# Strassen's block products for the last FFN product of a two-layer transformer kernel, and four ternary weight blocks moved to a later stage

## The chip, the cores and the metric

The kernel runs on the 8 cores of one Trainium2 chip. Every core takes one batch element (2048 tokens of 1024 numbers) and all the weights; the cores exchange nothing. The metric is the device time of the slowest core, in microseconds (us). Below, PE is the matrix engine, DVE the vector engine, ACT the scalar engine, POOL the general one and SP the engine whose queue issues most transfers.

## The reference

Two layers, each of the form x + attention(xn) + ffn(xn), with xn the layer norm of x. Only the second layer's FFN matters here:

```python
def _quantize(W):
    gamma = jnp.mean(jnp.abs(W))
    return jnp.clip(jnp.round(W / (gamma + EPS)), -1.0, 1.0)
...
h = jax.nn.relu(jnp.einsum('bsd,fd->bsf', x, _quantize(W1)) + b1)
out = jnp.einsum('bsf,df->bsd', h, _quantize(W2)) + b2
```

W1 is 4096 x 1024 and W2 is 1024 x 4096. Their quantised values are -1, 0 and 1 ("ternary"), which 8-bit floats hold exactly. Layer 0 is an attention with decaying weights and an FFN of one 4-bit matrix with a low-rank term; layer 1's attention is of the same linear kind.

## The kernel before

Each engine has a queue written out by hand: `pe.do`, `dve.do`, `act.do` and the like append an instruction with the tokens it must wait for, and an engine runs its list strictly in that order. A wait of one instruction therefore holds up all that is behind it. PSUM has 8 banks of 128 x 512, handed out in turn by `take()`; a group of matmuls that adds up in one bank waits on its first matmul for `freed[b]`, the last reader of that bank.

The tokens are cut in 4 tiles of 512 (index `j`), each of 4 chunks of 128 (index `c`, or `m` within the tile). After the layer-0 preparation the loop at L812 goes over the tiles, and in each tile PE does: `scores0` (layer-0 scores, masked by DVE at L630 with masks that DVE at L612 and ACT at L615 or L617 make two groups ahead), `out0` for 4 chunks (L673, layer 0's output, 8 matmuls with the FFN matrix and then one per 128 tokens of scores, in each of two halves), with `turn1` behind it (eight transposes of a normalised chunk, L306, and a copy to the tile `XN`, L321, on DVE), `gproj` for the next tile, `vproj` for 4 chunks (evicted by ACT, L336), `scores1` (evicted by DVE, L713 and L716) and `pv1` for 4 chunks (L731 on DVE adds the result to the residual, and POOL's queue stores it to `res_d`). In the last tile there is no `gproj`, and the turn of chunk 15 stands in front of `vproj(14)` (L852).

Between these groups `quant(n)` puts weight work in the queues. A unit is one block of 128 x 1024 weights: SP loads it (512 KB), DVE compares it with the two thresholds (L774, then L780) and writes an 8-bit ternary block. 64 units are needed: 0 to 31 for W1, 32 to 63 for W2. A block's second DVE instruction is queued behind the next block's first. Before, tile 2 asks for 4 units in `vproj`, 6 in `scores1` and 6 in `pv1` (L873: 2, 2, 1, 1), tile 3 for 8 in `vproj` (L858), 8 in `scores1` and 12 in `pv1` (L875), and the rest are asked for by `quant(21)` at L926, behind the first FFN group. The stores and loads of SP stand in one queue.

Then the second layer's FFN runs tile by tile (L922). `ffn1(j, fc)`, for the 32 blocks `fc` of the hidden layer, does 8 matmuls and a relu on ACT (L894) that writes `hid(fc)`, 512 columns of the tile `V` in bf16. `out1(c)`, for the 4 chunks, does two groups (halves of the 1024 outputs) of 32 matmuls: hidden block as the stationary operand, ternary W2 block `w2q(fc, ..)` as the moving one. DVE adds each bank to the residual (L916), and SP stores the chunk as 512 KB (L920). So the FFN is 4 times 256 matmuls of `ffn1` and 256 of `out1`:

```python
tok = group(b, [(hid(fc)[:, 128 * m:128 * m + 128], w2q(fc, hf * 512, 512),
                 h_tok[fc], w2_tok[fc]) for fc in range(NF)])
```

`res_load(c)` brings the residual of chunk c back from `res_d` into one of six buffers, and waits for the store of the chunk that had the buffer before.

Of the kernel before, what the change touches and what calls it, by code (L numbers as in the profile page):

```python
# [14 lines left out]
D = 1024  # L15
# [69 lines left out]
def build_nc():  # L85
# [36 lines left out]
    def chan(name):  # L122
        return Chan(nc, ctx, name)
# [89 lines left out]

    freed, take = ps_ring()

    def group(b, pairs, osl=None, before=None, firsts=None):

        n = len(pairs)
        tok = None
        for k, pr in enumerate(pairs):  # L220
            lhs, rhs = pr[0], pr[1]
            toks = list(pr[2:])
            if k == 0:
                toks += [freed[b]]
                if before is not None:
                    toks += list(before)
            o = pb[b][:, :] if osl is None else pb[b][:, 0:osl]
            fn = (lambda t, o=o, lhs=lhs, rhs=rhs, f=(k == 0), l=(k == n - 1):
                  t.matmul(o, lhs, rhs, start=f, stop=l))  # L229
            if k == n - 1:  # L230
                tok = pe.do(fn, *toks)
            else:
                pe.quiet(fn, *toks)
        return tok
# [461 lines left out]
    def turn1():  # L696
        c, h, tn = ln1_open.pop(0)
        bt = ln_turn(h, tn)
        xn_tok[c] = ln_land(bt, c, dve)


    def scores1(j):
# [109 lines left out]
    for j in range(NT):  # L812
        for k in scores0(j):
            if j == 0 and 6 <= k < 14:
                lora(k - 6, 0)
                lora(k - 6, 1)
            if j > 0 and k % 2 == 1:
                stat_unit()
        if j == 0:
            for u in range(4):  # L820
                stat_load(u)
            for c in range(6):
                resid_load(c)
            for c in range(4):
                resid_bias(c)
        for m in range(4):
            c = 4 * j + m
            t_o0[c] = out0(c)
            if m > 0:
                turn1()  # L830
            if m == 0 and j > 0 and j < 3:
                resid_load(c + 4)
                resid_load(c + 5)
            if m == 2 and j < 3:
                resid_bias(4 * j + 4)
                resid_bias(4 * j + 5)
            stat_unit(3)
            if c == 9:
                thr_sums()
        if j + 1 < NT:  # L840
            for ec, t_g in gproj(j + 1):
                if ec % 2 == 1:
                    stat_unit()
            turn1()
        if j == 2:
            thr_scale()
            for k in range(4):
                stage_free[k] = st_used[k]
        t_v1 = None
        for m in range(4):  # L850
            if j == 3 and m == 2:
                turn1()  # L852
            t_v1 = vproj(4 * j + m, Wp, wp_tok)
            stat_unit()
            if j == 2:
                quant(1, t_g)
            if j == 3:
                quant(2, t_o0[15])  # L858
        for i in scores1(j):
            if i % 2 == 1:  # L860
                stat_unit()
                if j == 2:
                    quant(1, t_g)
                if j == 3:
                    for k in range(4):
                        stage_free[4 + k] = stage_free[4 + k] or t_v1
                    quant(1, t_o0[15])
        for m in range(4):
            c = 4 * j + m
            pv1(c)  # L870
            stat_unit()
            if j == 2:
                quant(2 if m < 2 else 1, t_g)  # L873
            if j == 3:
                quant(3, t_o0[15])  # L875
            if m in (1, 2) and j < 3:
                resid_load(c + 5)
            if m == 3 and j < 3:
                resid_bias(4 * j + 6)
                resid_bias(4 * j + 7)  # L880
# [16 lines left out]
        h_tok[fc] = t  # L897

    r_tok = [None] * NCH
    ch_out = [chan(f"out{k}") for k in range(6)]  # L900
    ch_yl = [chan(f"yl{k}") for k in range(6)]
    out_tok = [None] * NCH

    def res_load(c):
        fr = out_tok[c - 6] if c >= 6 else None
        r_tok[c] = ch_yl[c % 6].dma(sp, rbuf[c], bass.AP(res_d.tensor, c * 128 * D, [[D, 128], [1, D]]),
                                    fr, y_tok[c], *(y_tok[10:] if c < 6 else ()))

    def out1(c):
        m = c % 4  # L910
        buf = rbuf[c]
        for hf in range(2):
# [4 lines left out]
                buf[:, hf * 512:hf * 512 + 512], pb[b][:, :], buf[:, hf * 512:hf * 512 + 512], ALU.add),  # L917
                tok, r_tok[c])
            freed[b] = t
        out_tok[c] = ch_out[c % 6].dma(sp, bass.AP(out.tensor, c * 128 * D, [[D, 128], [1, D]]), buf, t)  # L920

    for j in range(NT):  # L922
        for fc in range(NF):
            ffn1(j, fc)
            if j == 0 and fc == 0:
                quant(21)  # L926
                for c in range(6):
                    res_load(c)
        for m in range(4):
            c = 4 * j + m  # L930
            out1(c)
            if c + 6 < NCH:
                res_load(c + 6)

    sp.prog.append((tuple(out_tok[10:]), lambda e: None, None, 0))

    with nc.Block() as blk:
        @blk.tensor
# [91 lines left out]
```

How the kernel before makes its waits and increments, by code:

```python
    def emit(self, eng):  # L55
        seen = {}
        for after, fn, sem, inc in self.prog:
            for tok in after:
                if tok is None:
                    continue
                s, v = tok
                if seen.get(s.name, 0) < v:
                    seen[s.name] = v
                    eng.wait_ge(s, v)
            inst = fn(eng)
            if inst is not None and inc:
                inst.then_inc(sem, inc)
```

## Time and profile before

| | |
|---|---|
| median of 3 runs | 1042.32 us (1042.05 to 1043.18) |
| the profiled execution's own time | 1042.14 us |
| its span, first to last instruction, slowest core | 1040.1 us |
| spans of the 8 cores | 1034.2 to 1040.1 us |
| PE busy in the span | 1009.9 us, 97% |
| DVE, ACT, POOL busy | 384.7, 314.8 and 112.5 us |

The profile is one execution. Its span lies 2.0 us below its time: what is around the first and last instruction. Busy shares are means over stages that differ, so the rows further down are read by stage. "L229 PE" is a matmul of the helper `group`; a row names the tiles it writes and reads, as `pb<-R,V` for a group that reads the ternary W2 blocks (in R) and the hidden tile (in V). The granted clock is the share of the full TensorE clock (2.4 GHz) that the chip let through.

### The profile page before, as it was taken

The numbers are of one execution on the slowest core, as the hardware profiler recorded it, in microseconds if no ns is written. First come the engines' busy times: TensorE is split into PE (matmuls) and PEld (weight loads), VectorE is DVE, ScalarE is ACT, GpSimd is POOL, SyncE is SP. The second block draws the span as 40 slices with busy tenths as digits, with TensorE's granted clock in tenths as the row PEclk, the third lists the DMA queues.
The fourth block names the chain that finished last, engine by engine and source line by source line (L and its number), as shares of the span: only waits on it lengthen the run. The fifth ranks groups of instructions, "written<-read, shape, count | busy, mean of one in ns | idle before, by whom it ended". The sixth has DMA issues, their size and how long they took to land.

```text
span 1040.1 us, 13147 instructions; the slowest of 8 cores (1034.2 to 1040.1 us)
## 1 busy us (share of the span) xinstructions
PE 1009.9 (97%) x4912; PEld 466.3 (45%) x4912; DVE 384.7 (37%) x581; ACT 314.8 (30%) x545; POOL 112.5 (11%) x101
## 2 busy tenths in 40 slices
PE   4899999999999999999889999999999999999998
PEld 1445444344444444445334444444444444444443
DVE  0587025634154235468689997010001000100011
ACT  0566433425764744310120044003310232013300
POOL 3200000054023303501320000000000000000000
PEclk9999999999999999999899999999999999999999
DMA  9999451075896782327345988121011100200010
GB/s 139 214 232 228 69 162 46 1 223 168 230 293 220 223 263 82 122 88 223 116 116 168 295 268 266 41 81 41 0 41 62 61 1 1 81 40 1 1 41 40
DMA packets 39343, 129.72 MB, mean 125 GB/s; under 512 B 4306, under 2 KB 4690, under 8 KB 39282
## 3 DMA queue, kind: packets, MB, share of 16 engines
q1 hardware_dynamic: 27730, 99.37, 31.3%
q0 software_dynamic: 11264, 29.43, 12.6%
q8 instruction: 40, 0.66, 0.2%
q14 instruction: 21, 0.17, 0.1%
q10 hardware_dynamic: 288, 0.10, 0.0%
HBM read 124.75 MB, written 16.78 MB: 136 GB/s over the span
## 4 chain that ended last, share of the span: by engine, by line
PE 86%; DMA 7%; DVE 4%; issue 2%; POOL 1%; ACT 0%; SPq 0%; DVEq 0%; ACTq 0%; POOLq 0%
PE pb L229 73%; PE pb L673 11%; DMA R<-WoT 2%; DMA R<-kern 2%; DVE R L780 1%; PE pb L306 1%; DMA P<-Wd 1%; DMA R<-W1T 1%; DMA XR<-x 1%; POOL R L81 1%; DVE R L523 0%; PE pb L530 0%; DVE R L524 0%; SPq L81 0%; DMA col<-bnc 0%
## 5 line engine op out<-in xcount | busy, mean ns | idle before, releaser
L229 PE MATMUL pb<-XN,R 128*128 128x512 bf16 x1280 | 277.6, 379 | 0.0
L229 PE MATMUL pb<-R,V 128*128 128x512 fp8e4 x1024 | 221.7, 379 | 0.0
L894 ACT ACTIVATE V<-pb,smallS 128x512 bf16<-128x512 f32 x128 | 88.0, 687 | 349.0 <-PE pb L229 349.0
L229 PEld LDWEIGHTS pb<-XN,R 128*128 128x128 fp8e4 (+1 forms) x1280 | 125.1, 98 | 150.3
L916 DVE TENSOR_TENSOR R<-pb,R 128x512 f32<-128x512 f32 x32 | 22.1, 692 | 369.2 <-PE pb L229 369.2
L229 PEld LDWEIGHTS pb<-R,V 128*128 128x128 bf16 x1024 | 100.2, 98 | 120.8
L229 PE MATMUL pb<-R,XN 128*128 128x512 bf16 (+3 forms) x576 | 118.9, 361 | 0.5 <-ACT R L336 0.5
L229 PEld LDWEIGHTS pb<-R,XN 128*128 128x128 bf16 x576 | 53.8, 98 | 58.2 <-issue 4.2
L577 ACT ACTIVATE R<-R 128x1024 f32<-128x1024 f32 x64 | 67.2, 1051 | 14.2 <-DMA R<-W1T 10.0
L229 PE MATMUL pb<-R 128*128 128x512 bf16 x320 | 69.6, 379 | 0.8 <-ACT R L331 0.8
L673 PE MATMUL pb<-V,P 128*128 128x512 bf16 x272 | 65.4, 383 | 3.5 <-DVE P L630 3.3
L229 PE MATMUL pb<-XR,XN 128*128 128x512 bf16 x256 | 57.8, 386 | 4.8 <-DVE XN L321 4.8
L673 PE MATMUL pb<-R,XN 128*128 128x512 bf16 x256 | 62.2, 387 | 0.0
L229 PE MATMUL pb<-XN 128*128 128x512 bf16 (+3 forms) x320 | 59.5, 347 | 0.0
L229 PE MATMUL pb<-V,P 128*128 128x512 bf16 x272 | 59.4, 379 | 0.0
L229 PEld LDWEIGHTS pb<-R 128*128 128x128 bf16 x320 | 31.2, 98 | 38.5 <-issue 1.2
L336 ACT CAST V<-pb 128x512 bf16<-128x512 f32 x64 | 36.2, 590 | 35.9 <-PE pb L229 35.3
L692 POOL TENSOR_TENSOR R<-R,b2r 128x1024 f32<-128x1024 f32 x16 | 38.6, 2410 | 65.6 <-ACT R L691 62.5
L229 PEld LDWEIGHTS pb<-XN 128*128 128x128 bf16 x320 | 30.3, 98 | 29.8
L673 PEld LDWEIGHTS pb<-V,P 128*128 128x128 bf16 x272 | 26.8, 99 | 37.4 <-issue 6.3
L649 POOL TENSOR_TENSOR R<-R 128x1024 f32<-128x1024 f32 x16 | 38.7, 2430 | 31.2 <-DMA R<-x 31.2
L681 DVE TENSOR_TENSOR R<-pb,R 128x512 f32<-128x512 f32 x32 | 21.8, 688 | 52.5 <-PE pb L673 41.2
(95 smaller groups left out, 684.2 us busy)
## 6 DMA issues: line engine op xcount, KB each, us to landing
R<-W1T SPq DMA_DIRECT2D x64, 512.0 KB, 5.3
R<-W2T SPq DMA_DIRECT2D x44, 512.0 KB, 5.3
XR<-W2T SPq DMA_DIRECT2D x20, 512.0 KB, 5.6
XR<-x SPq DMA_DIRECT2D x16, 512.0 KB, 8.7
R<-x POOLq DMA_DIRECT2D x16, 512.0 KB, 10.5
res_d<-R POOLq DMA_DIRECT2D x16, 512.0 KB, 7.3
R<-res_d SPq DMA_DIRECT2D x16, 512.0 KB, 3.5
out<-R SPq DMA_DIRECT2D x16, 512.0 KB, 2.7
```

The lines of the kernel that those rows point to most:

```text
L81: q.prog.append((after, lambda e: e.dma_start(dst, src, **kw), self.sem, 16))
L229: t.matmul(o, lhs, rhs, start=f, stop=l))
L306: fn = (lambda p, dc=dc: p.transpose(pbB[b][:, dc * 128:(dc + 1) * 128], o[:, dc * 128:(dc + 1) * 128], ident[:, :]))
L336: t = act.do(lambda s: s.copy(o, pb[b][:, 0:n]), tok, *after)
L577: st_used[k] = act.do(lambda s, k=k, u=u: s.activation(st_slot[k], st_slot[k], AF.Abs, accum_out=wsum[:, u:u + 1]), st_land[u], t_ldb[2])
L649: xb_tok[c] = pool.do(lambda g: g.tensor_add(rbuf[c], rbuf[c], b0r), xl_tok[c], t_b0)
L673: t.matmul(pb[bs[hf]][:, :], lhs, rhs, start=f, stop=l))
L681: t = dve.do(lambda v, hf=hf: v.tensor_tensor(buf[:, hf * 512:hf * 512 + 512], pb[bs[hf]][:, :], buf[:, hf * 512:hf * 512 + 512], ALU.add) ...
L692: b2_tok[c] = pool.do(lambda g: g.tensor_add(buf, buf, b2r[:, :]), tr, t_b2)
L780: tb = dve.do(lambda v: v.scalar_tensor_tensor(dst, stage[s], thr[:, e:e + 1], A8s[a], ALU.is_gt, ALU.subtract, saturate=False), ta, *after)
L894: t = act.do(lambda s: s.activation(hid(fc), pb[b][:, :], AF.Relu, bias=small[:, S_B1 + fc:S_B1 + fc + 1]), tok)
L916: t = dve.do(lambda v, hf=hf, b=b: v.tensor_tensor(buf[:, hf * 512:hf * 512 + 512], pb[b][:, :], buf[:, hf * 512:hf * 512 + 512], ALU.add) ...
```

## The change

1. In tiles 1, 2 and 3 `out1` gives way to `pair(c)`: two chunks of 128 tokens by the two halves of 4096 hidden values, times the two hidden halves by two output halves of W2, computed with seven block products of 16 matmuls each (112) in the place of eight (128). Five of the seven take a difference of hidden blocks as the stationary operand (`diff`, one DVE instruction of 128 x 2048 bf16), and five take a sum or difference of ternary blocks as the moving one (`w2_sum`, 20 DVE instructions of 128 x 2048 in 8-bit floats, 12 of them in tile 0's output stage and 8 behind `ffn1(1, 0)`). Each product is added to or taken from one or two quarters of the residual (`gather`, 12 DVE instructions of 128 x 512 for a pair, where `out1` has 4 for two chunks).
2. Tile 2's `pv1` asks for 1, 1, 1, 1 units of `quant`, tile 3's `vproj` for 1, 1, 2, 2, and the FFN's first call for 25 instead of 21.
3. Chunk 15's copy to `XN` goes to ACT; the other 15 layer-1 chunks stay on DVE.
4. Stores of the output are 32 of 256 KB instead of 16 of 512 KB.

Two unused arguments of `group` are dropped as well (not shown).

```diff
@@ -696,7 +694,7 @@
     def turn1():
         c, h, tn = ln1_open.pop(0)
         bt = ln_turn(h, tn)
-        xn_tok[c] = ln_land(bt, c, dve)
+        xn_tok[c] = ln_land(bt, c, act if c == 15 else dve)
     def scores1(j):
@@ -855,7 +853,7 @@
             if j == 2:
                 quant(1, t_g)
             if j == 3:
-                quant(2, t_o0[15])
+                quant(1 + m // 2, t_o0[15])
         for i in scores1(j):
             if i % 2 == 1:
                 stat_unit()
@@ -870,7 +868,7 @@
             pv1(c)
             stat_unit()
             if j == 2:
-                quant(2 if m < 2 else 1, t_g)
+                quant(1, t_g)
             if j == 3:
                 quant(3, t_o0[15])
             if m in (1, 2) and j < 3:
@@ -897,16 +895,22 @@
         h_tok[fc] = t
     r_tok = [None] * NCH
-    ch_out = [chan(f"out{k}") for k in range(6)]
+    ch_out = [[chan(f"out{k}{h}") for h in range(2)] for k in range(6)]
     ch_yl = [chan(f"yl{k}") for k in range(6)]
-    out_tok = [None] * NCH
+    out_tok = [()] * NCH
     def res_load(c):
-        fr = out_tok[c - 6] if c >= 6 else None
+        fr = out_tok[c - 6] if c >= 6 else y_tok[10:]
         r_tok[c] = ch_yl[c % 6].dma(sp, rbuf[c], bass.AP(res_d.tensor, c * 128 * D, [[D, 128], [1, D]]),
-                                    fr, y_tok[c], *(y_tok[10:] if c < 6 else ()))
+                                    y_tok[c], *fr)
+    def store(c, hf, tok):
+        out_tok[c] += (ch_out[c % 6][hf].dma(
+            sp, bass.AP(out.tensor, c * 128 * D + 512 * hf, [[D, 128], [1, 512]]),
+            rbuf[c][:, 512 * hf:512 * hf + 512], tok),)
     def out1(c):
         m = c % 4
         buf = rbuf[c]
         for hf in range(2):
@@ -917,22 +921,146 @@
                 buf[:, hf * 512:hf * 512 + 512], pb[b][:, :], buf[:, hf * 512:hf * 512 + 512], ALU.add),
                 tok, r_tok[c])
             freed[b] = t
-        out_tok[c] = ch_out[c % 6].dma(sp, bass.AP(out.tensor, c * 128 * D, [[D, 128], [1, D]]), buf, t)
+            store(c, hf, t)
+        return tok
+    XR8 = XR.ap().bitcast(FP8)
+    w2lo = R8[0].rearrange("p (a c) -> p a c", a=16)
+    w2hi = R8[1].rearrange("p (a c) -> p a c", a=16)
+    def halves(q):
+        f = slice(4 * q, 4 * q + 4)
+        return {"11": w2lo[:, f, 0:512], "12": w2lo[:, f, 512:1024],
+                "21": w2hi[:, f, 0:512], "22": w2hi[:, f, 512:1024]}
+    sums = {"12+22": XR8[:, 0:8192], "21+11": XR8[:, 8192:16384], "11-22": R8[4][:, 8192:16384]}
+    s_tok = {}
+    def w2_sum(name, q, *after):
+        h = halves(q)
+        if name in sums:
+            dst = sums[name].rearrange("p (a c) -> p a c", a=16)[:, 4 * q:4 * q + 4, :]
+        else:
+            dst = h["12" if name == "11+12" else "21"]
+        a, op, b = h[name[0:2]], name[2], h[name[3:5]]
+        s_tok[name, q] = dve.do(lambda v: v.tensor_tensor(
+            dst, a, b, ALU.add if op == "+" else ALU.subtract, saturate=False), w2_tok[31], *after)
+    def w2_blk(name, f):
+        if name in sums:
+            return sums[name][:, f * 512:f * 512 + 512], s_tok[name, f // 4]
+        if name == "11":
+            return w2q(f, 0, 512), None
+        if name == "11+12":
+            return w2q(f, 512, 512), s_tok[name, f // 4]
+        if name == "22":
+            return w2q(16 + f, 512, 512), None
+        return w2q(16 + f, 0, 512), s_tok[name, f // 4]
+    Hv = V.ap().rearrange("p (a c) -> p a c", a=NF)
+    dbuf = {"5": P[:, 0:2048], "2": P[:, 2048:4096], "1": P[:, 4096:6144], "6": P[:, 6144:8192],
+            "7": xnat[:, :]}
+    d_free = {k: None for k in dbuf}
+    d_tok = {}
+    def diff(k, m):
+        t1, t2 = slice(128 * m, 128 * m + 128), slice(128 * m + 128, 128 * m + 256)
+        lo, hi = slice(0, 16), slice(16, 32)
+        x, y = {"5": ((lo, t1), (hi, t1)), "2": ((lo, t2), (hi, t2)), "1": ((lo, t1), (hi, t2)),
+                "6": ((lo, t2), (lo, t1)), "7": ((hi, t1), (hi, t2))}[k]
+        dst = dbuf[k].rearrange("p (a c) -> p a c", a=16)
+        d_tok[k] = dve.do(lambda v: v.tensor_tensor(dst, Hv[:, x[0], x[1]], Hv[:, y[0], y[1]], ALU.subtract),
+                          h_tok[15] if k == "6" else h_tok[31], d_free[k])
+    def pair(c):
+        m = c % 4
+        r = {"11": rbuf[c][:, 0:512], "12": rbuf[c][:, 512:1024],
+             "21": rbuf[c + 1][:, 0:512], "22": rbuf[c + 1][:, 512:1024]}
+        done = {"11": r_tok[c], "12": r_tok[c], "21": r_tok[c + 1], "22": r_tok[c + 1]}
+        def product(k, name):
+            prs = []
+            for f in range(16):
+                blk, bt = w2_blk(name, f)
+                if k == "3":
+                    prs.append((hid(f)[:, 128 * m:128 * m + 128], blk, h_tok[f], bt))
+                elif k == "4":
+                    prs.append((hid(16 + f)[:, 128 * m + 128:128 * m + 256], blk, h_tok[16 + f], bt))
+                else:
+                    prs.append((dbuf[k][:, f * 128:f * 128 + 128], blk, d_tok[k], bt))
+            b = take()
+            tok = group(b, prs)
+            if k in dbuf:
+                d_free[k] = tok
+            return b, tok
+        def gather(bt, *parts):
+            b, tok = bt
+            for blk, op in parts:
+                done[blk] = dve.do(lambda v, blk=blk, op=op: v.tensor_tensor(
+                    r[blk], r[blk] if op == ALU.subtract else pb[b][:, :],
+                    pb[b][:, :] if op == ALU.subtract else r[blk], op), tok, done[blk])
+            freed[b] = done[parts[-1][0]]
+        add, sub = ALU.add, ALU.subtract
+        if m == 0:
+            for k in "52167":
+                diff(k, m)
+        gather(product("3", "12+22"), ("12", add), ("22", add))
+        gather(product("4", "21+11"), ("21", add), ("11", add))
+        gather(product("5", "22"), ("11", add), ("12", sub))
+        store(c, 1, done["12"])
+        if m == 0:
+            diff("5", 2)
+        gather(product("2", "11"), ("21", add), ("22", sub))
+        store(c + 1, 0, done["21"])
+        if m == 0:
+            diff("2", 2)
+        gather(product("1", "11-22"), ("11", add), ("22", add))
+        if m == 0:
+            diff("1", 2)
+        gather(product("6", "11+12"), ("22", add))
+        store(c + 1, 1, done["22"])
+        if m == 0:
+            diff("6", 2)
+        gather(product("7", "21+22"), ("11", add))
+        store(c, 0, done["11"])
+        if m == 0:
+            diff("7", 2)
+    first3 = [(n, q) for n in ("12+22", "21+11", "11-22") for q in range(4)]
+    t_f2 = None
     for j in range(NT):
         for fc in range(NF):
             ffn1(j, fc)
             if j == 0 and fc == 0:
-                quant(21)
+                quant(25)
                 for c in range(6):
                     res_load(c)
-        for m in range(4):
-            c = 4 * j + m
-            out1(c)
-            if c + 6 < NCH:
-                res_load(c + 6)
-    sp.prog.append((tuple(out_tok[10:]), lambda e: None, None, 0))
+            if j == 1 and fc == 0:
+                for n in ("11+12", "21+22"):
+                    for q in range(4):
+                        w2_sum(n, q, t_f2, s_tok["12+22", q], s_tok["21+11", q])
+        if j == 0:
+            for m in range(4):
+                t_f2 = out1(m)
+                for n, q in first3[3 * m:3 * m + 3]:
+                    w2_sum(n, q)
+                res_load(m + 6)
+        else:
+            for u in range(2):
+                c = 4 * j + 2 * u
+                pair(c)
+                for k in range(2):
+                    if c + k + 6 < NCH:
+                        res_load(c + k + 6)
+    sp.prog.append((tuple(t for o in out_tok[10:] for t in o), lambda e: None, None, 0))
     with nc.Block() as blk:
         @blk.tensor
```

## Rows read from the trace of the kernel before

**Rows 1.** The page's head and its part 1, slowest core (core 5).

```profile
span 1040.1 us, 13147 instructions; the slowest of 8 cores (1034.2 to 1040.1 us)
...
PE 1009.9 (97%) x4912; PEld 466.3 (45%) x4912; DVE 384.7 (37%) x581; ACT 314.8 (30%) x545; POOL 112.5 (11%) x101
```

**Rows 2.** Waits of PE on core 5: total us, times, longest.

```profile
PE pb L229 <- DVE XN L321: 4.8, 1, 4.8
PE pb L673 <- DVE P L630: 3.3, 2, 2.7
```

**Rows 3.** Timeline of PE, core 5, tile 3's layer-0 output and vproj: start, us.

```profile
496.59 1.89 PE L673 MATMUL pb<-R,XN 128*128 128x512 bf16 x8
501.22 0.59 PE L673 MATMUL pb<-V,P 128*128 128x512 bf16 x1 [2.74 <-DVE P L630]
502.41 1.77 PE L673 MATMUL pb<-V,P 128*128 128x512 bf16 x3 [0.60 <-DVE P L630]
...
508.57 1.89 PE L673 MATMUL pb<-R,XN 128*128 128x512 bf16 x8
...
530.15 0.61 PE L306 MATMUL pb<-identS,xnat 128*128 128x128 bf16 x8
...
539.01 5.15 PE L229 MATMUL pb<-XR,XN 128*128 128x512 bf16 x16 [4.79 <-DVE XN L321]
544.00 25.23 PE L229 MATMUL pb<-XN 128*128 128x512 bf16 x128
```

**Rows 4.** Timeline of DVE, core 5, from tile 2's pv1 to tile 0's ffn1.

```profile
488.72 0.75 DVE L774 TENSOR_SCALAR A8b<-R,col 128x1024 fp8e4<-128x1024 f32 x1 [2.61 <-DMA R<-W1T]
...
496.98 3.37 DVE L780 SCALAR_TENSOR_TENSOR R<-R,col,A 128x1024 fp8e4<-128x1024 f32 x1
...
538.17 0.69 DVE L321 COPY XN<-pb 128x1024 bf16<-128x1024 bf16 x1
...
597.04 0.74 DVE L774 TENSOR_SCALAR A8b<-XR,col 128x1024 fp8e4<-128x1024 f32 x1
...
644.46 1.28 DVE L780 SCALAR_TENSOR_TENSOR R<-R,col,A8b 128x1024 fp8e4<-128x1024 f32 x1
```

**Rows 5.** Busy time by windows, core 5, the FFN: the granted clock is after POOL.

```profile
594.00:1030.00 436.00, 436.00 (x2022) 197.65 (x2020) 70.22 (x82) 87.97 (x128) 0.53 (x1) 1.00 0.19 65
```

**Rows 6.** Timeline of PE, core 5: tile 0's ffn1 and its output stage.

```profile
594.10 55.42 PE L229 MATMUL pb<-XN,R 128*128 128x512 bf16 x256
649.35 55.42 PE L229 MATMUL pb<-R,V 128*128 128x512 fp8e4 x256
```

**Rows 7.** Groups by line and form, core 5: busy us, mean ns, idle before.

```profile
L894 ACT ACTIVATE V<-pb,smallS 128x512 bf16<-128x512 f32 x128 | 88.0, 687 | 349.0 <-PE pb L229 349.0
...
L916 DVE TENSOR_TENSOR R<-pb,R 128x512 f32<-128x512 f32 x32 | 22.1, 692 | 369.2 <-PE pb L229 369.2
...
L382 DVE SCALAR_TENSOR_TENSOR P<-xnat,P 128x1024 bf16<-128x1024 bf16 x16 | 19.6, 1226 | 2.5 <-DMA P<-Wd 1.0
...
L321 ACT COPY XN<-pb 128x1024 bf16<-128x1024 bf16 x16 | 16.0, 1000 | 0.0
```

**Rows 8.** Busy time by windows, core 5; the granted clock is after POOL.

```profile
500.00:505.00 5.00, 3.05 (x7) 0.91 (x8) 4.01 (x8) 1.15 (x2) 1.61 (x1) 0.62 0.80 307
```

**Rows 9.** The tile out's stores, core 5.

```profile
DMA to landing us min/median/max: 2.6/2.7/2.8
```

**Rows 10.** Transfers by issue: the load of a small table.

```profile
smallS<-small ACTq DMA_DIRECT2D x1, 64.0 KB, 1.8
```

**Rows 11.** The list of all cores: one row.

```profile
core 0: 1037.8 us, clock 0.997
```

**Rows 12.** Waits of PE on core 0: total us, times, longest.

```profile
PE pb L673 <- DVE P L630: 2.6, 3, 1.4
```

**Rows 13.** Timeline of POOL, core 5: a residual add, and its last instruction.

```profile
496.68 2.58 POOL L649 TENSOR_TENSOR R<-R 128x1024 f32<-128x1024 f32 x1 [0.69 <-DMA R<-x]
...
597.66 0.53 POOL L81 DMA_DIRECT2D res_d<-R  x1 [6.63 <-DVE R L731]
```

More of the change, by code:

```diff
@@ L214, in build_nc, with group @@
     freed, take = ps_ring()
-    def group(b, pairs, osl=None, before=None, firsts=None):
+    def group(b, pairs, osl=None):
         n = len(pairs)
@@ L224, in group @@
                 toks += [freed[b]]
-                if before is not None:
-                    toks += list(before)
             o = pb[b][:, :] if osl is None else pb[b][:, 0:osl]
```

## The prediction

> **What bounds the kernel now.** I read the page first: PE is busy for 1009.9 of 1040.1 us [rows 1], so a matmul that is left out is worth its full pace, and little else is, except what makes PE wait. Then the waits of PE. Behind the start of the kernel, which the change doesn't touch, two matter: 4.8 us for the copy of a chunk to XN and 3.3 us for masked scores in P [rows 2]. The timeline places both in tile 3's attention stages [rows 3], and DVE's timeline says why: at 496.98 DVE is in a ternary block, and at 538.17 it makes chunk 15's copy behind four ternary blocks, though the transposes had been done since 530.8 [rows 3, 4]. From 544 to the end PE never waits; in the FFN it runs at granted clock 1.00 [rows 5], and 256 matmuls take 649.35 - 594.10 = 55.25 us, 0.2158 us each, with output groups at the same pace [rows 6].
>
> **Matmuls left out.** A pair takes 7 x 16 = 112 matmuls for 2 x 2 x 32 = 128. Six pairs save 96, at 0.2158: **20.7 us**, all on PE, which is the path. Operand kinds stay (bf16 stationary, 8-bit moving, 512 columns), and shorter groups cost nothing: the 8-matmul groups of ffn1 run at the pace of the 32-matmul ones [rows 6].
>
> **DVE's new work in the FFN.** DVE idled 369.2 us before L916 [rows 7], so the question is only lateness. Neither diff nor sum is in the trace. For 128 x 2048 bf16 with two sources, the nearest row is L382, two bf16 sources and 1024 columns in 1.23 us [rows 7]: that is the lower end, two of them, 2.45, the upper. I take 2.3, near the upper, since the columns double and only the fixed part is saved. For the 8-bit sum the ends are one and two times L780's 1.28 us [rows 4]; I take the upper, 2.56. Now the first pair of a tile, with time 0 at the end of ffn1. The relu's 0.69 us [rows 7] and a signal put the first diff's start at about 0.9; diffs 5, 2, 1, 6, 7 end at 3.2, 5.5, 7.8, 10.1, 12.4. PE does products 3 and 4 first, straight from the hidden tile, 16 x 0.2158 = 3.45 us each, and wants the diffs at 6.9, 10.4, 13.8, 17.3, 20.7. No wait. The gathers then run late (12 of some 0.69, and five diffs for the second pair, 20 us more), so DVE ends the pair's work near 32, when PE has been 8 us in the second pair. Nobody waits for that: the second pair needs its first diff at 31.1, and that one is done before 20; a bank is wanted again only eight groups on, at least 24 us later. The 12 sums in tile 0's output stage are at most 31 us in PE's 55.2, the 8 behind ffn1(1, 0) at most 20.5 in 55.2. Cost 0; without the lead each late microsecond of diff 5 would cost one per tile.
>
> The Trainium skill, VectorE: DVE Perf Modes, section "The perf-mode tier table", gives a bf16 tensor_tensor of 2048 elements double pace, 1224 ns, and names no faster mode for 8-bit data. By that, DVE would be through a pair before PE, and rival C below would have next to no chance; no row here shows this instruction.
>
> **Four units moved.** A unit costs DVE 0.75 + 1.28, with its gap 2.06. Two leave tile 2's pv1, 4.1 us. Their loads also have more time to land, so the wait of 2.61 at 488.72 [rows 4] should shrink. DVE then comes to the mask and the masked scores near 495 to 496 instead of 500.3, and out0(12) wants the first score when its eight leading matmuls end, 496.59 + 1.73 = 498.3. So the first wait goes, 2.74 + 0.60 = **3.3 us**. It also cost clock: 24 matmuls lie between 496.59 and 508.57 [rows 3], 11.98 us, where 24 x 0.2158 is 5.18; less the 3.34 waited, **3.5 us** went because the clock fell towards its lower level behind the wait (0.62 of 2.4 GHz granted in 500 to 505 [rows 8]). I take all of it.
>
> Two more leave vproj's stage of tile 3, and chunk 15's copy goes to ACT, where it takes 1.00 us against 0.69 on DVE [rows 4, 7]. Behind it on ACT are the evictions of vproj(14) and vproj(15); those banks are wanted eight groups later, so 1 us is hidden. PE asks for chunk 15 at 539.01 - 4.79 = 534.2, and the transposes end at 530.15 + 0.61 [rows 3]: 3.4 us for a copy of 1.0. The second wait goes, **4.8 us**, and its slow matmuls too: 16 in 544.00 - 539.01 = 4.99 us, 3.45 at full pace, **1.5 us**. ACT's queue has room: the FFN has not begun, and the residual's scaling for that chunk is done by then.
>
> What is late next: the last W2 block. Before, DVE wrote it at 645.7 [rows 4], and the first output group wants block 31 at 649.35 + 31 x 0.2158 = 656.0, slack 10.3. DVE's four extra units take 4 x 2.06 = 8.2 of it (in pv1 of tile 3 DVE runs some 3 us behind PE both times, 597.04 for chunk 15 against PE's 594.10, so the earlier start moves both alike). Slack left 2.1 us: cost 0, thin.
>
> **The stores.** The last one of 512 KB landed 2.6 to 2.8 us after issue; 64 KB took 1.8 [rows 9, 10]. For 256 KB I take the middle, 2.2: **0.5 us** (bounds 0 to 0.9). The other 31 are issued with PE at work. SP issues 16 more, at the end of its busy time. A residual load stands behind its pair's stores and is wanted a stage later.
>
> **The sum**, against the profiled execution's own time of 1042.14: 20.7 + 3.3 + 3.5 + 4.8 + 1.5 + 0.5 = 34.3, so 1007.8. Another core may end last: core 5 without its two waits and with full clock is 1040.1 - 8.1 - 5.0 = 1027.0; core 0 has 1037.8, less 0.003 of it for its clock 0.997 (3.1), less 2.6 and the same 4.8 [rows 11, 12], 1027.3. With such a spread, and the profiled execution 0.2 below the median of 1042.32, I say **1008.5**.
>
> **Rivals.**
> *A, the first wait stays in part* (0.16). POOL's residual add at 496.68 lies on DVE's 3.37 us block, which takes 1.28 elsewhere [rows 4, 13]. It does not move with DVE, and the masks now run beside it: L612 or a unit could be 2 us late, and the slack to 498.3 is 2 to 3. For: the fourth score needs a mask made two groups before, through ACT as well. If wait and clock stay whole, 6.8 back: 1015.3; a small wait, 1 us: 1009.5.
> *B, W2's last blocks are late* (0.08). Slack 2.1; a transfer wait of 2.61 or a slow DVE instruction of 2.1 more [rows 4] each eats it. Against: POOL stops at 597.66 [rows 13]. With both, 2.6 late, and perhaps 1.5 of clock: 1011 to 1013.
> *C, diffs bind* (0.05). The first pair of each tile waits if a diff takes over 4 us (0.9 + 5d against 20.7) or over 6 for the first. At 5 us: 5.2 in each of three tiles, 1024. For: the same DVE instruction took 2.6 times as long beside POOL; against: POOL is silent in the FFN.
> *D, the clock falls in the new products* (0.04), the other side. The hidden tile is a relu's output, many of its values zero; a difference of two has few zeros, and a sum of ternary blocks fewer. More of the array toggles on all 8 cores at once. PE time there is 6 x 112 x 0.2158 = 145.0 us, and the change loses once 145.0/x - 145.0 is over 34.3, at a clock below 0.81. At 0.62 [rows 8]: 88.9 more, 1097. Against: the whole FFN runs at 1.00, its dense ffn1 groups (a normalised x as the moving operand) too [rows 5].
> The Trainium skill, TensorE: Matmul & The Clock Gate, section "Part 1: The HAM clock gate (the "warmup" mystery)", says that a limit on peak current holds a die at 13/16 once three cores run dense matmuls, depending on the data. By that the new products would lose 33.5 us and the time would be 1042. The trace disagrees: all eight cores are dense in the FFN and core 5 shows 1.00 [rows 5].
> *E, the second wait stays* (0.03), since ACT is held up: 6.3 back, 1015. The change doing less than it says would look like C or E.
>
> **How the numbers follow.** The forecast, 1006 to 1011, has 0.64. The range of 8 in 10 reaches over A, B and E and leaves out C, D and part of the forecast's low side: 1005 to 1016. Some 0.2% (2 us) is what a measurement here can tell from no change. Slower needs D below 0.81 or something I don't see: 0.04. Faster 0.95, same 0.01.
>
> **What would show it.** PE matmuls 4816 for 4912; no PE wait over 0.5 us from 490 to 545 of before, and granted clock 1.00 there; output stages of tiles 1 to 3 at 48.3 us instead of 55.2 each; DVE's last L780 some 2 us ahead of block 31's matmul. I am wrong if a pair takes longer than 24.2 us, if its clock is under 1.00, or if a wait for a W2 block stands at the start of tile 0's output stage.

## The result, and the profile after

The changed kernel takes 1013.18 us (median of 4 runs, 1012.9 to 1014.05) against 1042.18: ratio 0.9721, 95% interval 0.9705 to 0.9738. The forecast was 1008.5, the range 1005 to 1016. The profiled execution took 1013.08 us with a span of 1011.3, and its slowest core is core 6. In some executions of the changed kernel, the one before and several variants, one die or both were granted a lower clock, 0.82 to 0.97 as a mean over the span, and took longer, up to 1213 us; all ratios and rows below are of executions without that. Here are its head and part 1, the counterpart of [rows 1]:

```profile
span 1011.3 us, 13104 instructions; the slowest of 8 cores (1007.4 to 1011.3 us)
...
PE 982.6 (97%) x4737; PEld 456.5 (45%) x4816; DVE 492.0 (49%) x678; ACT 316.2 (31%) x546; POOL 112.6 (11%) x101
```

4816 weight loads are the 4912 less 96 (79 matmul records are missing on this core, so the matmuls themselves count 4737). DVE's work rose by 107 us and cost nothing in the FFN: on none of the eight cores does PE wait there. PE's timeline of core 6 in tile 0's FFN and tile 1's output stage:

```profile
586.37 55.42 PE L227 MATMUL pb<-XN,R 128*128 128x512 bf16 x251
641.63 55.42 PE L227 MATMUL pb<-R,V 128*128 128x512 fp8e4 x256
697.10 55.20 PE L227 MATMUL pb<-XN,R 128*128 128x512 bf16 x250
752.13 7.07 PE L227 MATMUL pb<-XR,V 128*128 128x512 fp8e4 x32
759.04 13.98 PE L227 MATMUL pb<-R,P 128*128 128x512 fp8e4 x64
772.85 3.62 PE L227 MATMUL pb<-R,xnat 128*128 128x512 fp8e4 x16
776.31 7.07 PE L227 MATMUL pb<-XR,V 128*128 128x512 fp8e4 x32
```

A pair is the 32 matmuls from the hidden tile, the 64 from the differences in P and the 16 from those in xnat: 776.31 - 752.13 = 24.18 us, where 112 x 0.2158 is 24.17. The granted clock is 1.00 on every core, in the field after POOL as in [rows 5]; here core 6:

```profile
640.00:1010.00 370.00, 366.89 (x1687) 166.52 (x1703) 136.90 (x137) 67.38 (x98) 0.00 (x0) 1.00 0.13 46
```

What is left stands in the waits of PE on core 6, the counterpart of [rows 2], and in PE's timeline at the start of tile 3's layer-0 output, the counterpart of [rows 3]:

```profile
PE pb L671 <- DVE P L628: 3.0, 2, 2.7
PE pb L304 <- DVE xnat L293: 1.1, 2, 0.6
```

```profile
496.57 1.89 PE L671 MATMUL pb<-R,XN 128*128 128x512 bf16 x8
498.30 0.38 PE L671 MATMUL pb<-V,P 128*128 128x512 bf16 x1
501.37 0.84 PE L671 MATMUL pb<-V,P 128*128 128x512 bf16 x2 [2.69 <-DVE P L628]
502.55 0.59 PE L671 MATMUL pb<-V,P 128*128 128x512 bf16 x1 [0.34 <-DVE P L628]
502.93 3.35 PE L671 MATMUL pb<-R,XN 128*128 128x512 bf16 x8
506.12 1.03 PE L671 MATMUL pb<-V,P 128*128 128x512 bf16 x4
506.98 1.89 PE L671 MATMUL pb<-R,XN 128*128 128x512 bf16 x8
```

The wait for XN is gone. The wait for P is not: 3.03 us, and 24 matmuls took 506.98 - 496.57 = 10.41 us, so that 10.41 - 5.18 - 3.03 = 2.2 went to the clock. These 5.2 us are about the distance to the sum of the prediction: it had 34.3 us for the profiled execution, and 1042.14 - 1013.08 is 29.1. (The 0.6 us of the other line are new: at 521.57, a turn behind tile 3's layer-0 output, PE waits 0.58 us, and so on all eight cores, where it was at most 0.25 before. Only kernels in which tile 2's `pv1` asks for 1, 1, 1, 1 units show it; its cause stays open.) DVE and POOL on core 6 at the place of the wait for P show why it stayed:

```profile
494.95 2.70 DVE L610 SCALAR_TENSOR_TENSOR R<-R,col 128x384 f32<-128x384 f32 x1
497.58 0.28 DVE L628 TENSOR_TENSOR P<-pb,R 128x128 bf16<-128x128 f32 x1
497.96 2.92 DVE L610 SCALAR_TENSOR_TENSOR R<-R,col 128x512 f32<-128x512 f32 x1
500.81 1.59 DVE L628 TENSOR_TENSOR P<-pb,R 128x256 bf16<-128x256 f32 x3
...
518.05 0.69 DVE L281 BATCH_NORM_STATS2 col<-R 128x6 f32<-128x512 f32 x1
```

```profile
494.26 2.98 POOL L647 TENSOR_TENSOR R<-R 128x1024 f32<-128x1024 f32 x1
498.00 2.34 POOL L647 TENSOR_TENSOR R<-R 128x1024 f32<-128x1024 f32 x1 [0.76 <-DMA R<-x]
...
517.82 2.35 POOL L690 TENSOR_TENSOR R<-R,b2r 128x1024 f32<-128x1024 f32 x1 [2.75 <-ACT R L689]
```

DVE did come early, at 494.95 where it had come behind the block that ended at 496.98 + 3.37 = 500.35 [rows 4], and so the masks met POOL's residual adds. The two mask instructions end at 497.65 and 500.88, 0.4 and 0.5 us behind POOL's ends of 497.24 and 500.34. On cores 3, 4 and 5 only the first mask was caught, and their wait for P is 0.9 us; on the other five both were, 2.2 to 3.0 us.

Only the second collision is new. In the kernel before, the first add had caught something of DVE on every core too: a ternary block on cores 0 and 3 to 6 (3.37 us for 1.28 on core 5 [rows 4]), the first mask, 2.70 us, on cores 1, 2 and 7. So a part of the old wait was POOL's. The second add had started only at 499.5 to 505.2, behind the masks, since its chunk's load landed later; this is core 5 of before:

```profile
503.39 2.34 POOL L649 TENSOR_TENSOR R<-R 128x1024 f32<-128x1024 f32 x1 [4.13 <-DMA R<-x]
```

In the changed kernel POOL idles at most 1.8 us between its two adds, 0.76 on core 6, where it was 2.9 to 6.7 before. With tile 2's `pv1` as before (below) it is 3.0 to 5.0 again, so it is the two moved units that bring the second add forward; that their loads no longer stand in that stage fits it.

The Trainium skill, SBUF — State Buffer, section "Who interferes with whom", says that a DVE instruction with two SBUF inputs and a GpSimd one that reads SBUF exclude each other, and that the later one is blocked until the first is done. The rows agree that the two exclude each other: the mask reads two SBUF tensors and ends just behind POOL, and POOL's first add, which starts while DVE is in L778, takes 2.98 us and not its usual 2.35. Who was first they don't settle, since the second mask's record starts 0.04 us ahead of POOL's and it is held up all the same. L281, which reads one tensor, takes its usual 0.69 us inside POOL's instruction at 517.82, and so does L628, whose other input is in PSUM; this is core 0, where POOL's add runs from 396.14 to 398.50:

```profile
396.69 0.69 DVE L628 TENSOR_TENSOR P<-pb,R 128x512 bf16<-128x512 f32 x1 [1.03 <-PE pb L227]
```

A single SBUF tensor doesn't always save an instruction, though: the first comparison of a ternary block, L774 before and L772 after, reads one and is held up as well. That happens on all eight cores of both kernels, in front of the copy of chunk 15 to XN, and it is a part of the second wait, which the prediction had put down to DVE's four blocks alone. Core 5 of before, DVE and then POOL:

```profile
530.30 2.65 DVE L774 TENSOR_SCALAR A8b<-R,col 128x1024 fp8e4<-128x1024 f32 x1
```

```profile
529.22 3.19 POOL L692 TENSOR_TENSOR R<-R,b2r 128x1024 f32<-128x1024 f32 x1 [2.73 <-ACT R L691]
```

The comparison takes 0.75 us elsewhere, so some 1.9 of the 4.8 us were POOL's. That is an estimate from these rows; no run moves this add.

### The profile page after: what moved, and what is told of

Same layout as the page of the kernel before. It is cut to its first block, busy times and chain, and to the rows that moved or that the text cites. A ratio compares the mean times of both kernels' runs of the same rounds, so it can differ in the third digit from the quotient of the medians.

```text
span 1011.3 us, 13104 instructions; the slowest of 8 cores (1007.4 to 1011.3 us)
## 1 busy us (share of the span) xinstructions
PE 982.6 (97%) x4737; PEld 456.5 (45%) x4816; DVE 492.0 (49%) x678; ACT 316.2 (31%) x546; POOL 112.6 (11%) x101
## 4 chain that ended last, share of the span: by engine, by line
PE 88%; DMA 6%; DVE 3%; issue 2%; POOL 1%; ACT 0%; SPq 0%; DVEq 0%; ACTq 0%; POOLq 0%
PE pb L227 76%; PE pb L671 10%; DMA R<-WoT 2%; DMA R<-kern 2%; PE pb L304 1%; DMA P<-Wd 1%; DMA XR<-x 1%; POOL R L81 1%; DVE R L521 0%; PE pb L528 0%; DVE R L522 0%; SPq L81 0%; DVE R L610 0%; ACT R L334 0%; DMA col<-bnc 0%
## 5 line engine op out<-in xcount | busy, mean ns | idle before, releaser
L976 DVE TENSOR_TENSOR P<-V 128x2048 bf16<-128x2048 bf16 x24 | 28.5, 1219 | 141.8 <-ACT V L892 141.8
L227 PE MATMUL pb<-R,P 128*128 128x512 fp8e4 x384 | 83.9, 379 | 0.0
L1005 DVE TENSOR_TENSOR R<-pb,R 128x512 f32<-128x512 f32 x60 | 39.5, 688 | 64.1 <-PE pb L227 64.1
L227 PEld LDWEIGHTS pb<-R,P 128*128 128x128 bf16 x384 | 37.6, 98 | 45.3
L227 PE MATMUL pb<-XR,XN 128*128 128x512 bf16 x249 | 55.2, 379 | 0.4
L227 PE MATMUL pb<-R,V 128*128 128x512 fp8e4 x256 | 55.4, 379 | 0.0
L679 DVE TENSOR_TENSOR R<-pb,R 128x512 f32<-128x512 f32 x32 | 21.8, 688 | 53.3 <-PE pb L671 41.7
L227 PEld LDWEIGHTS pb<-XN 128*128 128x128 bf16 x320 | 30.3, 98 | 29.8
```

The costliest lines, as they stand in the source:

```text
L679: t = dve.do(lambda v, hf=hf: v.tensor_tensor(buf[:, hf * 512:hf * 512 + 512], pb[bs[hf]][:, :], buf[:, hf * 512:hf * 512 + 512], ALU.add) ...
L976: d_tok[k] = dve.do(lambda v: v.tensor_tensor(dst, Hv[:, x[0], x[1]], Hv[:, y[0], y[1]], ALU.subtract), h_tok[15] if k == "6" else h_tok[3 ...
L1005: done[blk] = dve.do(lambda v, blk=blk, op=op: v.tensor_tensor(r[blk], r[blk] if op == ALU.subtract else pb[b][:, :], pb[b][:, :] if op == ...
```

## The experiments

Each ran with the kernel before on its chip, whose median was 1042.8 to 1045.5 us; ratios are to that. Unless said otherwise an edit is made to the changed kernel.

**The parts alone.** Strassen's products and the halved stores, with all units and the copy as before:

```diff
-                quant(1 + m // 2, t_o0[15])
+                quant(2, t_o0[15])
...
-                quant(1, t_g)
+                quant(2 if m < 2 else 1, t_g)
...
-        xn_tok[c] = ln_land(bt, c, act if c == 15 else dve)
+        xn_tok[c] = ln_land(bt, c, dve)
...
-                quant(25)
+                quant(21)
```

> The changed kernel with the ternary units asked for as before (tile 2's pv1 2, 2, 1, 1; tile 3's vproj 2 each; 21 behind the first FFN group) and chunk 15's copy back on DVE; Strassen's products and the halved stores stay. My theory, that the parts add: 96 matmuls at 0.2158 us and a store that lands 0.6 us sooner, 1042.2 - 20.7 - 0.6 = 1020.9, with both waits of before (3.3 and 4.8 us on core 5) still there. Rival, that the new products carry a hidden cost or give more than their matmuls (clock, DVE): more than 1.5 us away from 1020.9.

Measured: ratio 0.9802 (0.9784 to 0.9820), 1024.85 against 1045.46, 20.6 us less, give or take 1.9; 21.3 were expected. Every core still waits 4.8 us for XN and 1.0 to 3.7 for P.

The same edits the other way round, made to the kernel before:

```diff
-                quant(2, t_o0[15])
+                quant(1 + m // 2, t_o0[15])
...
-                quant(2 if m < 2 else 1, t_g)
+                quant(1, t_g)
...
-        xn_tok[c] = ln_land(bt, c, dve)
+        xn_tok[c] = ln_land(bt, c, act if c == 15 else dve)
...
-                quant(21)
+                quant(25)
```

> The kernel before with only the four units moved and chunk 15's copy on ACT; no Strassen, stores of 512 KB. Theory: 1013.2 + 20.7 + 0.6 = 1034.5; the wait for XN gone, the wait for P still 1 to 3 us. Rival, that the gain of the two parts overlaps (Strassen hides a part of the waits, or the waits come back elsewhere): 1037 or more, or 1032 or less.

Measured: 0.9912 (0.9897 to 0.9928), which is 9.2 us less by the ratio (7.5 to 10.8), where 7.7 were expected. The theory stands, though only just, and the interval touches the rival's 10.2 as well. 20.6 + 9.2 = 29.8 against 29 to 31 for the whole change: within these intervals the parts add, and Strassen's hides none of the waits. No core waits for XN. For P two cores wait 2.9 and 3.0 us and six only 0.9 to 1.3: how many cores POOL's second add catches differs from execution to execution.

**POOL's adds out of the way.** Chunks 14 and 15 get their residual add behind the last masked score; it is wanted only by their own output:

```diff
-            if m == 3 and j < 3:
+            if m == 3 and j < 2:
                 resid_bias(4 * j + 6)
                 resid_bias(4 * j + 7)
...
+        if j == 3:
+            resid_bias(14, p_tok[15])
+            resid_bias(15)
```

(`resid_bias` takes the token to wait for as its second argument; not shown.)

> The changed kernel with POOL's two residual adds of chunks 14 and 15 made to wait for tile 3's last masked score (they are wanted 12 us later). Theory, rival A of the prediction: the two mask instructions took 2.70 and 2.45 to 2.92 us on the slow cores because POOL's add ran beside them; alone they take 0.60 and 0.75, the wait for P falls under 1.2 us on every core, the clock stays at 1.00, and the time is 1013.2 - 2.2 to 2.7 (wait) - 1 to 2 (clock) = about 1009.5. Rival, that transfers slow DVE there (their engines are 0.8 to 0.95 busy) or that DVE is late by its own units: the mask instructions stay at 2.7 us and the time at 1013.

Measured: 0.9670 (0.9655 to 0.9686), some 3.5 to 5.3 us below the changed kernel's ratios of 0.9704 and 0.9721. No core waits for P, and none shows a clock below 1.00 there. DVE and POOL on core 0:

```profile
496.86 0.61 DVE L610 SCALAR_TENSOR_TENSOR R<-R,col 128x384 f32<-128x384 f32 x1
497.38 0.29 DVE L628 TENSOR_TENSOR P<-pb,R 128x128 bf16<-128x128 f32 x1
497.78 0.75 DVE L610 SCALAR_TENSOR_TENSOR R<-R,col 128x512 f32<-128x512 f32 x1
498.44 1.60 DVE L628 TENSOR_TENSOR P<-pb,R 128x256 bf16<-128x256 f32 x3
```

```profile
495.62 0.53 POOL L81 DMA_DIRECT2D res_d<-R  x1 [4.12 <-DMA R<-x]
500.19 4.66 POOL L647 TENSOR_TENSOR R<-R 128x1024 f32<-128x1024 f32 x2 [4.04 <-DVE P L628]
```

The masks take 0.61 and 0.75 us, and POOL's work starts when they are done. Both rivals fall: DVE's own units are as they were, and the DMA engines are busier than in the changed kernel (0.94 of 495 to 500 us on core 0, against 0.38), with the masks at full speed all the same. Something else shows on core 0, in PE's waits:

```profile
PE pb L227 <- DVE R L778: 0.6, 1, 0.6
```

PE now reaches W2's last block 0.6 us before DVE has written it. The other cores have -0.04 to 1.8 us of slack left, so rival B of the prediction is real as soon as PE gains a little more.

**Chunk 15's copy back on DVE.**

```diff
-        xn_tok[c] = ln_land(bt, c, act if c == 15 else dve)
+        xn_tok[c] = ln_land(bt, c, dve)
```

> The changed kernel with chunk 15's copy to XN back on DVE. Which of two edits removed the second wait? If the copy's move did: the wait is back nearly whole, 4 to 5 us and 1.5 of clock, 1018 to 1020. If two units fewer ahead of it did most: DVE reaches the copy 4.1 us sooner than before, PE waits 0.7 to 1.0 us, clock unharmed, 1014.

Measured: 0.9712 (0.9696 to 0.9727), and this wait on all eight cores:

```profile
PE pb L227 <- DVE XN L319: 0.7, 1, 0.7
```

So of the 4.8 us of the second wait the two units taken out of vproj's first half gave 4.1, and the move to ACT the last 0.7. (Tile 2's units can't have reached it: between the masks and that copy DVE idles for PE, 2.83 us at 508.65 on core 5.) The prediction had not split them. The collision with POOL in front of the copy, 1.9 us, is still there in this run, so with POOL's add elsewhere the copy might have stayed on DVE; that was not run. The time doesn't tell this kernel from the changed one, 0.9721 and 0.9704.

**The changed kernel again**, on the chip of the next three, unaltered:

> The changed kernel unaltered, as the measure for the others of this chip. Both theories: ratio to before as measured first, 0.972 within its interval.

Measured: 0.9704 (0.9682 to 0.9725). Seven of the eight cores wait for P for 2.2 to 3.0 us, core 4 for 0.9.

**POOL late, and one unit back in tile 2's pv1**, in addition to the edit of POOL above:

```diff
-                quant(1, t_g)
+                quant(2 if m == 0 else 1, t_g)
...
-                quant(25)
+                quant(24)
```

> POOL's two adds behind the masked scores, and one of the four moved units back in tile 2's pv1 (2, 1, 1, 1; 24 behind the first FFN group), since DVE now idles 1.0, 1.6 and 1.9 us between pv1's chunks, 4.5 in all against 2.06 for a unit. Theory: DVE catches up before the masks, no wait for P, and the last W2 block gains 2 us of slack, so the 0.6 us that one core waited for it goes: ratio 0.966 to 0.967. Rival: the transfer of that unit is late in the crowded stage, the masks are late again by 1 us or more, ratio 0.969 or above.

Measured: 0.9656 (0.9639 to 0.9673), spans of 1003.8 to 1007.3 us on the eight cores. No core waits for P or for a ternary block, and W2's last block is written 2.9 to 4.5 us before PE wants it. Against the changed kernel on the same chip (0.9704) that is 0.0048, 5.0 us. The edit of POOL alone stood at 0.9670 on another chip, within both intervals, so the unit's own share stays open. This version has the lowest ratio of the study, ahead of both kernels.

**Two more units moved**, out of tile 3's pv1:

```diff
-                quant(3, t_o0[15])
+                quant(3 if m < 2 else 2, t_o0[15])
...
-                quant(25)
+                quant(27)
```

> The changed kernel with two more units moved from tile 3's pv1 (3, 3, 2, 2) to the FFN's call (27). DVE ended its last block 0.4 to 2 us before block 31's matmul in the changed kernel. Theory (rival B of the prediction at two units more): DVE needs 4.1 us more, PE waits 2 to 3.7 us at block 31 of the first output group, 1.5 us of clock may follow, ratio 0.975 to 0.978. Rival, that the slack is larger than the trace says, because DVE starts sooner when pv1 asks for less: no wait, 0.972.

Measured: 0.9706 (0.9688 to 0.9723), no change; one core waits 0.5 us for a ternary block. The theory is wrong and its rival's result right. The slack of W2's last block is -0.5 to 1.6 us on the eight cores, where the changed kernel has 0.4 to 1.9. From 540 us to the last block DVE is busy for 17 to 20 of every 20 us (cores 5 and 6 of the changed kernel), so where in that stretch a unit is asked for hardly moves the last one. Units taken from tile 2, where DVE idles afterwards, do make the last block later: with two of them back (next run) the slack is 4.3 to 6.6.

**Tile 2's pv1 as before**, the rest as changed:

```diff
-                quant(1, t_g)
+                quant(2 if m < 2 else 1, t_g)
...
-                quant(25)
+                quant(23)
```

> The changed kernel with tile 2's pv1 asking for 2, 2, 1, 1 units again and 23 in the FFN's call; vproj's 1, 1, 2, 2 and the copy on ACT stay. What did the two units of tile 2 buy at the first wait? If POOL's add decides there whatever DVE does before it, the wait for P is 1 to 3 us as in the changed kernel, and the ratio stays within 0.001 of it (0.970 to 0.973). If the two units mattered as the prediction had it (3.3 us of wait and up to 3.5 of clock on the slow cores), waits for P of 2.5 to 3.6 us with a deeper fall of the clock, ratio 0.973 to 0.976.

Measured: 0.9726 (0.9708 to 0.9744), within the intervals of the changed kernel's 0.9721 and 0.9704. The eight cores wait 2.0 to 3.1 us for P; with the units moved it is 0.9 to 3.0. The first mask now starts 1.7 to 3.2 us behind the first matmul of out0(12), in the changed kernel 1.6 us ahead of it on every core: the move lets DVE be 3 to 5 us earlier, and POOL takes it back. Core 7 shows the other order, POOL's add on a comparison of a ternary block in the place of the mask:

```profile
495.96 2.79 DVE L772 TENSOR_SCALAR A8b<-R,col 128x1024 fp8e4<-128x1024 f32 x1 [1.33 <-DMA R<-W1T]
```

**POOL late with tile 2's pv1 as before**: both edits together, `quant(23)` in the FFN.

> POOL's two adds behind the masked scores, and tile 2's pv1 at 2, 2, 1, 1 units as before the change (23 in the FFN's call). It asks whether the two units moved out of pv1 are needed once POOL is out of the way. If POOL's add was the whole of the wait: no wait for P over 0.5 us, ratio 0.966 to 0.967. If DVE's load counts as well: loads that land late (1.9 and 1.3 us of idle DVE in that schedule) and two more units put the first masked score near 499 against 498.5 wanted, waits for P of 0.5 to 1.5 us, clock unharmed or nearly, ratio 0.967 to 0.969.

Two times can be compared, 1012.8 and 1010.0 us, with a mean of 1043.0 of four of before (1042.1 to 1043.5); that is too few for an interval. Five cores don't wait for P, three wait 0.3, 1.1 and 1.6. In the kernel before, with the same units in `pv1` and POOL's adds in place, they waited 1.2 to 3.6. That points to POOL for most of the first wait already before the change, and DVE's load is a second, smaller cause: with POOL away the two moved units are worth the last 1 or 2 us, on some cores. One profile shows that; the time doesn't.

**Cover of the differences.** Each `diff` is made three times, or five, each waiting for the one before; only the last result counts:

```diff
-        d_tok[k] = dve.do(...,
-                          h_tok[15] if k == "6" else h_tok[31], d_free[k])
+        t = None
+        for _ in range(3):
+            t = dve.do(...,
+                       h_tok[15] if k == "6" else h_tok[31], d_free[k], t)
+        d_tok[k] = t
```

> Each of the 30 differences is made three times in a row, each waiting for the one before: about 3.7 us for one of 1.22. Theory of the cover: the first pair's diffs end at 4.7, 8.4, 12.2, 15.9, 19.7 after the end of ffn1 and are wanted at 6.9, 10.4, 13.8, 17.3, 20.7, no wait; in the second pair the last one or two may be late by up to 1 us, so 0 to 3 us in all, ratio 0.972 to 0.975. Rival, that DVE's work in the FFN is felt one for one: 30 times 2.5 us, 75 more.

Measured: 0.9786 (0.9770 to 0.9801), by the ratios 0.0082 or 8.6 us above the changed kernel on the same chip (0.9704), where at most 3 were expected. PE's timeline of core 5, tile 1's second pair:

```profile
776.57 7.07 PE L227 MATMUL pb<-XR,V 128*128 128x512 fp8e4 x32
783.47 10.52 PE L227 MATMUL pb<-R,P 128*128 128x512 fp8e4 x48
794.60 3.61 PE L227 MATMUL pb<-R,P 128*128 128x512 fp8e4 x16 [0.60 <-DVE P L978]
798.99 3.61 PE L227 MATMUL pb<-R,xnat 128*128 128x512 fp8e4 x16 [0.78 <-DVE xnat L978]
```

As expected the first pair never waits, with 3.8 us for a difference in the place of 1.22, and the second waits at its end, 1.4 us a tile, 4.1 in all. What I left out was the tail: DVE's gathers of the last pair run on when PE is done. The last starts at

```profile
1014.31 2.67 DVE L1008 TENSOR_TENSOR R<-pb,R 128x512 f32<-128x512 f32 x4
```

and ends at 1016.98, 3.8 us behind the last matmul, where in the changed kernel one gather of 0.69 us ends 0.8 behind it. 4.1 + 3.0 = 7.1, which the intervals don't tell from 8.6.

> Each difference made five times in a row, about 6.5 us for one of 1.29 with its gap. Theory, DVE in order against PE in order: the first pair's five diffs end 33 us after ffn1 where the last is wanted at 20.7, and the second pair's are spaced by gathers; a tile's output stage takes about 78 us instead of 48, so some 85 to 95 us more than the changed kernel in all, 1100 us. Rival, that PE's waits overlap with DVE's next diffs so that only the first pair pays, 12 us a tile: 1050 us.

Measured: 1102.8 us, ratio 1.0573 (1.0550 to 1.0596), as expected. PE waits in both pairs of each tile, 0.7 and then four times 2.84 us in the first and 1.8 to 4.0 in the second, and the granted clock falls to 0.98 over the span. Of the changed kernel's FFN the two runs say that the first pair has room for three times the differences' cost, but the second pair and the tail do not: three times cost some 7 to 9 us, and five times 89 (1.0573 against 0.9716 for a kernel with the changed FFN on the same chip).

**Stores of 512 KB again**, each behind the last addition to its chunk:

```diff
-        store(c, 1, done["12"])
...
-        store(c + 1, 0, done["21"])
...
-        store(c + 1, 1, done["22"])
-        store(c, 0, done["11"])
+        store2(c + 1, done["22"])
+        store2(c, done["11"])
```

(`store2` stores a whole chunk; tile 0 uses it as well, not shown.)

> The changed kernel with 16 stores of 512 KB again, each behind the last addition to its chunk. In the changed kernel a store of 256 KB landed 2.1 us after issue against 2.7 for 512 KB: only the last one is on the path, so 0.6 us later, ratio 0.0006 higher, within the interval; the landing of the last store is what to read. Rival, that the stores of the four quarters also compete for the queue or the engines: another change of more than 1 us either way.

Measured: 0.9716 (0.9694 to 0.9738). Neither the 0.6 us nor a rival of 1 or 2 us can be told at this interval. What can be read is the landing of the tile out's stores, first of the changed kernel (core 6), then of this one (core 3):

```profile
DMA to landing us min/median/max: 2.0/2.1/4.4
```

```profile
DMA to landing us min/median/max: 2.6/2.6/2.7
```

From the end of the last addition to the end of the span it is 2.7 us in the changed kernel and 3.0 both here and in the kernel before.

## Why the prediction was right, point by point

- *Matmuls left out*, 20.7 us: right. Strassen alone gave 20.6, its stores' 0.6 included; a pair takes 24.18 us, the output stages of tiles 1 to 3 48.4.
- *DVE's new work costs 0*: right, though the sizes were high. A difference takes 1.22 us and not 2.3, a sum 2.29 and not 2.56. The Trainium skill's 1224 ns (VectorE: DVE Perf Modes, "The perf-mode tier table") is what the trace now shows, 1219.
- *The first wait goes, 3.3 us and 3.5 of clock*: this step failed on five of eight cores of the profiled execution, and the slowest core of eight sets the time. The prediction had DVE at the masks by 495 to 496, which is right (494.95), and then gave the masks the 0.6 and 0.75 us that they take alone. They took 2.70 and 2.92; core 6 still lost 3.0 us of wait and 2.2 of clock. This is rival A, POOL's add on the masks; it had 0.16, and it got the mechanism and not the odds. One half of it was wrong too: POOL's adds did move. On core 5 the first went from 496.68 to 494.29, and the second, which the prediction did not look at, from 503.39 to 499.03; it starts when its chunk's load has landed, at another moment on each core. The slack of 2 to 3 us held one collision but for 0.9 us of wait (cores 3 to 5), not two.
- *The four units* moved out of two stages are not alike. The two of tile 2 bought nothing that can be measured as long as POOL's adds lie there; the two of vproj bought 4.1 us.
- *The second wait goes, 4.8 and 1.5*: right, 0 on all cores and full clock there. Not split between its two edits, and by the rows some 1.9 us of it had been POOL's last add on a ternary block.
- *W2's last block, slack 2.1*: near the number, and in part by luck. On core 6 it was written at 645.87 + 1.28 = 647.15 and wanted at 641.63 + 6.69 = 648.32, slack 1.2; core 5 had 0.4, core 0 1.9. The prediction let each of four units cost 2.06 us of slack and let DVE follow PE's earlier start. The run with two more units moved out of tile 3 lost none, and the one with tile 2's two units back has 4.3 to 6.6: so tile 2's units cost slack, and the rest went because PE came sooner to a DVE that was busy anyway.
- *The stores*, 0.5: 2.1 us to landing instead of 2.7, of which 0.3 to 0.4 show at the end of the span.
- *C*: no; and its price was too low. It let only the first pair wait. At 3.8 us a difference the second pair waits already, with the first still free, and the tail comes on top.
- *D*: no. The clock in the new products is 1.00 on all eight cores, so the price of D was never due. The Trainium skill (TensorE: Matmul & The Clock Gate, "Part 1") names a limit of 13/16, by which the time would have been 1042; the trace of this execution disagrees.
- *E*: no.

The forecast was 4.7 us low, nearly all of it the first wait; the range held because it had been drawn to reach over rival A.

## What to carry to other kernels

When work is taken off an engine ahead of a critical instruction, that instruction moves to another moment; look at what the other engines do then, not at what they did beside it before. Here DVE's mask and ternary instructions and POOL's adds held each other up where they met, so a POOL instruction of 2 to 3 us with slack of its own should be tied to a token behind the critical ones. A DVE instruction that takes several times its usual duration is the sign to look for: it stood in the rows of the kernel before. Adding work to an idle engine is free only within the lead that the order of the products gives it, and its tail behind the last matmul counts too.

## What was not expected of the hardware

- Beside POOL's add the mask instruction of 384 columns took 2.70 us on all eight cores, against 0.61 alone. It ends 0.4 us behind POOL's instruction whether it starts 0.69 us behind POOL's start (the changed kernel), 0.22 behind it (core 7 of the kernel before, 2.70 us as well) or 0.02 behind it (core 7 with two more units moved, 2.74 us).
- A wait for P of 2.2 to 2.7 us brought the lower clock on some cores, for about 2 us of loss, and not on others. On four of the five cores with such a wait in the changed kernel the granted clock was 0.67 to 0.75 from 500 to 505 us, while core 1 waited 2.2 us and kept 1.00; with stores of 512 KB it fell on one of four. Where no single wait for P was over 0.5 us (0.9 in all) it stayed at 1.00 in every run.
